# Head of a selective-scan stage: projections in a row, one gate Silu, one block's taps on GpSimd

## The diff under test

TensorE issues the four input projections one after another, then all the gates' (skip) products into another bank; ScalarE applies Silu to all four gates in one instruction. Block 1's three taps go to GpSimd, each as a scaling into a scratch tile and an addition. VectorE handles blocks 0, 2 and 3. The blocks reach the W_d1 and B/C products in the order 0, 2, 1, 3, and the last two B/C products stand behind the last W_d1 product.

```diff
@@ -1157,6 +1157,7 @@
         DX_AFTER = {1: 2, 5: 3}
         LAST_Q = (NQ - 1) * NN
         LOGS_AFTER = {2: 2, 4: 3}
+        ORDER, BY_POOL = (0, 2, 1, 3), 1
         small = Small(w["m_small"][0])
         split.slices.update(late_slices(nc, nc.sbuf_base))
         dxT = sb("m_dxT", [P, KE, NBLK, 2, P], F32R)
@@ -1206,6 +1207,7 @@
         xnT1_r, z_act, mv5_r = sem("xnT1_r"), sem("z_kept_r"), sem("mean_var5_r")
         padded, in_ps, cin_r, pad_r, gt_r, first_r, tap_r, cv_r, x2_r = (
             sem(n) for n in ("padded", "in_ps", "conv_in_r", "carried_r", "gate_r", "first_tap_r", "tap_r", "conv_r", "x2_r"))
+        gate_ps, scaled_r, pool_tap_r = (sem(n) for n in ("gate_ps", "scaled_taps_r", "pool_tap_r"))
         d1_ps, d1_r, d2_ps, z_r, az_r, ez_r, lz_r, dl_r, dx_r = (
             sem(n) for n in ("d1_ps", "d1_r", "d2_ps", "z_r", "abs_r", "exp_r", "ln_r", "delta_r", "dx_r"))
         bc_r = nm.bc_kept
@@ -1262,10 +1264,38 @@
             eng.memset(cin[:, :, 0, 0:KC - 1], 0.0).then_inc(padded, 1)
             nm.sems.clear_stale(eng)
             eng.wait_ge(w["m_small"][1], 16)
-            for e in range(KE):
+
+            def carried(e):
 
                 eng.wait_ge(cin_r, e + 2 if e else 1)
                 eng.tensor_scalar(cin[:, e, OWN, 0:KC - 1], cin[:, e, 0, P:], small.carry, None, ALU.mult).then_inc(pad_r, 1)
+
+            def scaled_tap(q):
+                return dec[:, 0, q, :].rearrange("p (h t) -> p h t", h=TT)
+
+            def scale_tap(q):
+                eng.tensor_scalar(scaled_tap(q), cin[:, BY_POOL, :, q:q + P], small.conv_w[:, BY_POOL * KC + q:BY_POOL * KC + q + 1],
+                                  None, ALU.mult).then_inc(scaled_r, 1)
+
+            def add_tap(q):
+                if q:
+                    eng.wait_ge(pool_tap_r, q)
+                else:
+                    eng.wait_ge(first_r, BY_POOL + 1)
+                eng.wait_ge(scaled_r, q + 1)
+                eng.tensor_tensor(cv[:, BY_POOL, :, :], cv[:, BY_POOL, :, :], scaled_tap(q), ALU.add).then_inc(pool_tap_r, 1)
+
+            carried(0)
+            carried(1)
+            eng.wait_ge(pad_r, 2)
+            scale_tap(0)
+            scale_tap(1)
+            carried(2)
+            scale_tap(2)
+            add_tap(0)
+            carried(3)
+            add_tap(1)
+            add_tap(2)
             eng.wait_ge(bt_r, 1)
             eng.wait_ge(diag_dve, 2)
             diagonal(eng, 2).then_inc(diag_pool, 1)
@@ -1306,25 +1336,37 @@
             for e in range(KE):
                 cols = slice(e * P, (e + 1) * P)
                 if e >= 3:
-                    eng.wait_ge(cin_r, e - 1)
-                    eng.wait_ge(gt_r, e - 2)
+                    eng.wait_ge(first_r, e - 2)
                 for k in range(KD):
                     if e == 0 and k == 1:
                         eng.wait_ge(xnT1_r, 1)
-                    eng.matmul(IN[e % 3][:, 0:S], w["m_in"][0][:, k, cols], nm.xnT[:, k, :], start=(k == 0), stop=(k == KD - 1))
+                    mm = eng.matmul(IN[e % 3][:, 0:S], w["m_in"][0][:, k, cols], nm.xnT[:, k, :], start=(k == 0), stop=(k == KD - 1))
+                mm.then_inc(in_ps, 1)
+            for e in range(KE):
                 for k in range(KD):
-                    mm = eng.matmul(IN[e % 3][:, S:S + P], w["m_skip"][0][:, k, cols], nm.xnT[:, k, OWN_T],
+                    mm = eng.matmul(TR[:, e * P:(e + 1) * P], w["m_skip"][0][:, k, e * P:(e + 1) * P], nm.xnT[:, k, OWN_T],
                                     start=(k == 0), stop=(k == KD - 1))
-                mm.then_inc(in_ps, 1)
+            mm.then_inc(gate_ps, 1)
             for name in ("m_d1", "m_bc", "m_d2"):
                 eng.wait_ge(w[name][1], 16)
-            for e in range(KE):
-                eng.wait_ge(x2_r, e + 1)
-                d1_mm = eng.matmul(D1, w["m_d1"][0][:, e, :], x2[:, e, :], start=(e == 0), stop=(e == KE - 1))
-                if e == KE - 1:
-                    d1_mm.then_inc(d1_ps, 1)
-                bc_mm = eng.matmul(BC[0:2 * NS, 0:S], w["m_bc"][0][:, e, :], x2[:, e, :], start=(e == 0), stop=(e == KE - 1))
-            bc_mm.then_inc(bc_ps, 1)
+
+            def to_delta(i):
+                e = ORDER[i]
+                eng.wait_ge(x2_r, i + 1)
+                return eng.matmul(D1, w["m_d1"][0][:, e, :], x2[:, e, :], start=(i == 0), stop=(i == KE - 1))
+
+            def to_bc(i):
+                e = ORDER[i]
+                return eng.matmul(BC[0:2 * NS, 0:S], w["m_bc"][0][:, e, :], x2[:, e, :], start=(i == 0), stop=(i == KE - 1))
+
+            to_delta(0)
+            to_bc(0)
+            to_delta(1)
+            to_bc(1)
+            to_delta(2)
+            to_delta(3).then_inc(d1_ps, 1)
+            to_bc(2)
+            to_bc(3).then_inc(bc_ps, 1)
 
             def z(e):
                 eng.matmul(Z[e], w["m_d2"][0][:, e * P:(e + 1) * P], d1[:, :], start=True, stop=True).then_inc(d2_ps, 1)
@@ -1401,6 +1443,7 @@
             z(0)
             z(1)
             eng.wait_ge(b2_r, 1)
+            eng.wait_ge(gt_r, 1)
             for k in range(NBLK):
                 mm = eng.transpose(TR[:, k * NS:(k + 1) * NS], b_twice[:, k, :, :].rearrange("p g t -> p (g t)"),
                                    nm.ident[0:NS, 0:NS])
@@ -1453,7 +1496,10 @@
             eng.activation(nm.xnT[:, 0, :], NORM_T[0][:, 0:S], ACT.Copy, scale=small.norm_w[:, 0:1]).then_inc(xnT_r, 1)
 
             def convolved(e):
-                eng.wait_ge(cv_r, e + 1)
+                if e == BY_POOL:
+                    eng.wait_ge(pool_tap_r, KC - 1)
+                else:
+                    eng.wait_ge(cv_r, max(e, 1))
                 eng.activation(x2[:, e, :], cv[:, e, :, :].rearrange("p h t -> p (h t)"), ACT.Silu,
                                bias=small.conv_b[:, e:e + 1]).then_inc(x2_r, 1)
 
@@ -1465,10 +1511,13 @@
                 if e:
                     eng.activation(cin[:, e, :, KC - 1:], rows, ACT.Copy).then_inc(cin_r, 1)
                 eng.activation(cv[:, e, :, :], rows, ACT.Copy, scale=small.conv_w[:, e * KC + KC - 1:(e + 1) * KC]).then_inc(first_r, 1)
-                eng.activation(gate[:, e, :], IN[e % 3][:, S:S + P], ACT.Silu).then_inc(gt_r, 1)
-                if e:
-                    convolved(e - 1)
-            convolved(KE - 1)
+                if e == 2:
+                    convolved(0)
+            convolved(2)
+            eng.wait_ge(gate_ps, 1)
+            eng.activation(gate[:, :, :], TR[:, :].rearrange("p (e t) -> p e t", e=KE), ACT.Silu).then_inc(gt_r, 1)
+            convolved(1)
+            convolved(3)
             eng.preload_act_table_set("natural_log_exp_and_others")
 
             def logs(e):
@@ -1560,14 +1609,14 @@
             for n in range(10, 12):
                 split.low(eng, "dve", n)
             eng.wait_ge(padded, 1)
-            for e in range(KE):
+            for i, e in enumerate((0, 2, 3)):
                 for q in range(KC - 1):
                     if q == 0:
                         eng.wait_ge(first_r, e + 1)
                         eng.wait_ge(cin_r, e + 2)
                         eng.wait_ge(pad_r, e + 1)
                     else:
-                        eng.wait_ge(tap_r, (KC - 2) * e + q)
+                        eng.wait_ge(tap_r, (KC - 2) * i + q)
                     eng.scalar_tensor_tensor(cv[:, e, :, :], cin[:, e, :, q:q + P], small.conv_w[:, e * KC + q:e * KC + q + 1],
                                              cv[:, e, :, :], ALU.mult, ALU.add).then_inc(cv_r if q == KC - 2 else tap_r, 1)
             split.low(eng, "dve", 12)
```

## The computation

```python
x = resid * rsqrt(mean(resid * resid) + eps) * norm_w     # 256 features
skip = x @ W_skip.T                                       # 512 features
x = x @ W_in.T                                            # 512 features
xc = causal depthwise convolution of x, 4 taps, + conv_b
x = silu(xc)
delta = softplus(x @ W_d1.T @ W_d2.T + b_d2)
Bt, Ct = x @ W_Bm.T, x @ W_Cm.T                           # 16 states each
h = exp(delta * A) * h + delta * x * Bt                   # step by step over 256 tokens
y = sum over the states of h * Ct, + x * W_D
out = resid + (y * silu(skip)) @ W_out.T
```

## Baseline

| what | value |
|---|---|
| time, median of 3 runs | 194.86 us (194.84 to 194.9) |
| profiled execution, its own time | 194.57 us |
| its span, slowest core | 192.8 us |
| granted TensorE clock, by core | 0.998 to 1.0 |
| busy share TensorE, VectorE, ScalarE, GpSimd | 91%, 79%, 61%, 34% |
| first projection starts, in the span | 91.25 us |
| first scan starts, in the span | 109.11 us |

### One profiled run, no edit

One profiled execution on the slowest core, in us unless ns is written; L12 is line 12 of the kernel. 1 busy time (PEld: TensorE's weight loads), 2 busy tenths in 40 slices (PEclk: granted clock), 3 DMA queues, 4 the chain that ended last, 5 costly groups with the idle time before them and its releaser, 6 DMA issues. The chain is left out here.

```text
span 192.8 us, 3668 instructions; the slowest of 8 cores (192.2 to 192.8 us)
## 1 busy us (share of the span) xinstructions
PE 176.3 (91%) x1304; PEld 154.8 (80%) x1304; DVE 152.9 (79%) x351; ACT 117.4 (61%) x253; POOL 65.5 (34%) x73
## 2 busy tenths in 40 slices
PE   7999999968889899999999888989899899999993
PEld 7887757548778699968936788989799698999993
DVE  2668589276969877978898999999999877999941
ACT  3365787984747644640577999785860069867330
POOL 5270456572210200003110399898986110000000
PEclk9999999999999999999999999999999999999999
DMA  6899999994000000000000700000605991000000
GB/s 154 247 314 330 315 334 322 353 338 166 2 0 3 0 0 0 3 0 0 2 0 2 221 0 2 3 2 0 228 21 170 281 297 69 3 0 3 0 0 27
DMA packets 5089, 20.31 MB, mean 105 GB/s; under 512 B 960, under 2 KB 1616, under 8 KB 3408
## 3 DMA queue, kind: packets, MB, share of 16 engines
q1 hardware_dynamic: 5072, 20.08, 32.5%
HBM read 19.94 MB, written 0.14 MB: 104 GB/s over the span
## 5 line engine op out<-in xcount | busy, mean ns | idle before, releaser
L1622 DVE TENSOR_TENSOR_SCAN m_h<-m_decay,m_u 128x256 f32<-128x256 f32 x64 | 37.5, 662 | 0.0
L1501 ACT ACTIVATE m_decay<-m_deltaT,m_A 128x256 f32<-128x256 f32 x64 | 26.6, 498 | 1.9 <-DVE m_h L1622 1.9
L221 DVE TENSOR_TENSOR experts_low<-experts,experts_high 128x768 fp32r<-128x768 f32 (+1 forms) x26 | 22.7, 902 | 0.0
L1361 PE MATMUL m_u<-m_b_diag,m_dxT 128*128 128x256 f32 x128 | 19.4, 294 | 3.2 <-DVE m_dxT L1587 2.1
L214 ACT ACTIVATE experts_high<-experts 128x768 fp32r<-128x768 f32 (+1 forms) x30 | 22.0, 794 | 0.0
L1361 PEld LDWEIGHTS m_u<-m_b_diag,m_dxT 128*128 128x128 f32 x128 | 16.3, 190 | 5.2 <-DVE m_h L1622 3.4
L1280 POOL TENSOR_TENSOR m_h<-m_h,m_C 128x512 f32<-128x512 f32 x15 | 19.1, 1291 | 3.6 <-DVE m_h L1622 3.6
L1376 PE MATMUL m_y<-m_h,identity 128*128 128x128 f32 x128 | 16.7, 276 | 0.1
L1376 PEld LDWEIGHTS m_y<-m_h,identity 128*128 128x128 f32 x128 | 15.4, 192 | 0.3 <-POOL m_h L1280 0.3
L1888 DVE SCALAR_TENSOR_TENSOR e_act<-e_up,e_share,e_silu 128x96 f32<-128x96 f32 (+2 forms) x34 | 8.9, 321 | 4.0 <-ACT e_silu L1825 2.3
L622 ACT ACTIVATE a_probsT<-a_scoresT 128x512 f32<-128x512 f32 x16 | 8.7, 595 | 3.4 <-PE a_scoresT L426 3.3
(11 more groups left out here) (386 smaller groups left out, 494.3 us busy)
## 6 DMA issues: line engine op xcount, KB each, us to landing
experts<-in_experts SPq DMA_DIRECT2D x9, 1152.0 KB, 14.9
f_gate<-in_f_gate SPq DMA_DIRECT2D x1, 1024.0 KB, 11.1
f_up<-in_f_up SPq DMA_DIRECT2D x1, 1024.0 KB, 13.6
f_down<-in_f_down SPq DMA_DIRECT2D x1, 1024.0 KB, 15.6
m_C<-c_scratch SPq DMA_DIRECT2D x1, 1024.0 KB, 5.4
wq<-in_wq SPq DMA_DIRECT2D x2, 256.0 KB, 4.6
wk<-in_wk SPq DMA_DIRECT2D x2, 256.0 KB, 5.7
m_in<-in_m_in SPq DMA_DIRECT2D x1, 512.0 KB, 16.8
```

Of the source, the lines that this page charges most:

```text
L221: eng.tensor_tensor(low[:, at], whole[:, at], high[:, at].bitcast(F32), ALU.subtract).then_inc({"dve": self.low_dve_r, "pool": self.low_po ...
L1361: mm = eng.matmul(U[k % 2][:, t * TB * NN:(t + 1) * TB * NN], dxT[:, e, t, a, :], M[:, q, t, :, :], start=(a == 0), stop=(a == 1))
L1501: op = eng.activation(dec[:, k % ND, n, :], delta[:, e, :], ACT.Exp, scale=A[:, at:at + 1])
L1622: op = eng.tensor_tensor_scan(hb[k % NB][:, n, :], dec[:, k % ND, n, :], ins[:, n, :], 0.0, ALU.mult, ALU.add)
```

## Timing with the edit

Run time went up by 1.6%.

| | before | after |
|---|---|---|
| time, median | 194.88 us (194.84 to 194.92) | 198.34 us |
| ratio | | 1.0165 (95% interval 1.0133 to 1.0198) |
| profiled execution, its own time | 194.57 us | 197.62 us |
| its spans by core | 192.2 to 192.8 us | 194.3 to 195.8 us |
| granted clock by core | 0.998 to 1.0 | 0.991 on cores 0, 2 and 7, 0.999 to 1.0 on the others |

The kernel became slower by 1.65%, that is 3.2 us. The median of after counts an execution in which one die ran at clocks of 0.82 to 0.88; the ratio leaves it out, and the three executions behind the ratio (197.62, 198.06 and 198.62 us) have a median of 198.06 us.

What follows compares the result with a forecast made beforehand. The head's chain up to the first W_d2 product was taken as the bound, with GpSimd and TensorE ending last; last Silus won nothing, late B/C products cost 0.3, partly given back: 194.86 + 0.2 = 195.05 us, 8 in 10 between 194.3 and 195.7.

Steps and rivals of the forecast that it cites:

- the two engines' work side by side at nearly the times of each alone: Head's taps: GpSimd operations priced at 0.85 and 0.74 us from nearest rows, a VectorE tap at 0.49.
- GpSimd's chain: Block 1's taps in the head: GpSimd ends them near 99.7 us, VectorE ends block 3 near 99.65.
- The scalings: Three added GpSimd operations for block 1's taps, with a nearest row of 0.85 us for 128x256.
- the additions: Three added GpSimd operations for block 1's taps, with a nearest row of 0.74 us for 128x256.
- the fourth carry: Carry copy on GpSimd behind a further scaling and addition, expected at 98.1 us.
- The way to slower that was named: GpSimd operations take another 0.1 us each beside VectorE's taps, additions end at 100.3, 195.6 us; slower had chance 0.30.
- The idle time of VectorE ahead of block 2: Two scalings put the third carry at 96.2 us, so VectorE idles about 1 us before block 2.
- TensorE was taken to run at one speed: Head's products: W_d1 and B/C groups counted at 0.43 to 0.63 us each, with no term for the clock.
- The first taps: VectorE's start of the convolution in the head: about 0.4 us earlier.
- The second carry: Carry copy on GpSimd in the head: near 93.8 us, where it was at 94.65 before.
- The late B/C products: Last two blocks' B/C products ahead of W_d2: it starts near 102.2 us instead of 101.86, 0.3 later.
- A shift of the head: A shift of the first W_d2 product should reach the end almost whole, as scans run nearly back to back.

## Afterwards

### Why the prediction was wrong

The prediction said 195.05 us, no measurable change; the change costs 3.2 us (1.65%). **The main cause is the move of block 1's taps to GpSimd.** With these taps put back on VectorE and all else of the change kept, the kernel took 195.18 us against 194.79 before. Their price has two parts: later Silus, 1.46 us (196.64 against 195.18, with TensorE kept busy so that its clock held), and the clock that falls while TensorE waits for them, 1.4 us (198.06 against 196.64; the intervals of the two ratios allow 0.4 to 2.4). Two steps of the prediction failed: it took the two engines' work side by side at nearly the times of each alone, and it had no term for TensorE's clock.

Point by point:

- *GpSimd's chain was expected to end at 99.7 us and VectorE's at 99.65.* They ended at 100.58 and 101.39. Two terms were mis-sized. The scalings were put at 0.85 us and took 1.19, 1.16 and 0.92; the additions, put at 0.74, took 0.96, 0.72 and 0.79. And VectorE's taps were put at 0.49 as if nobody ran beside them; beside GpSimd's additions they took up to 0.84, and the last three took 2.23 us instead of 1.47. VectorE's end, for which the last Silu waits, came 1.74 us late, and both terms are in it: the fourth carry, which stands behind the scalings and the first addition in GpSimd's list, was done at 99.03 us instead of 98.1, so that the last three taps started at 99.16, about 1.0 later than forecast, and they took 0.76 longer. With VectorE's taps cut to two columns (most of the convolution left out) the scalings took 0.93 us, the additions 0.72, and the kernel 195.12 us; such a tap took 0.22 us, and 0.77 beside an addition.
- *The way to slower that was named, GpSimd's six operations 0.1 us longer each beside the taps, with 195.6 us,* was right in kind and too small: they took 5.7 us together instead of 4.8, 0.16 more each. It left VectorE's own slowdown and the clock out.
- *The idle time of VectorE ahead of block 2* was expected at 1 us and was 1.21. That part of the argument held: two scalings stand ahead of the third carry in GpSimd's list.
- *TensorE was taken to run at one speed.* This is the step that failed by omission. After the first B/C product it waited for the second Silu, which came at 98.89 us instead of 97.19. On core 0 it was busy for 0.43 us of the 2 us from 97 us on, at clock 1.00, and its clock was 0.68 in the next 2 us and 0.50 (1.2 GHz) in the stretch 101 to 103; on core 2 four B/C instructions took 1.92 us, and 1.05 on a core whose clock held. In the profiled execution 3 of 8 cores fell, in the two others behind the ratio 7 and 6, and the slowest core sets the time. Eight idle products in the wait brought all cores back to 0.998 or more.
- *The first taps were to start 0.4 us earlier* as the gates' products no longer stand between the projections. They didn't: 94.13 us against 94.15, in both kernels 0.7 us behind the instruction ahead of them on VectorE. The second carry did come earlier, as predicted (done at 94.05, against 94.95). With the projections in a row, one gate Silu and the new block order alone, the kernel took 194.79 us, the same as before.
- *The late B/C products were to cost 0.3 us* (102.2 against 101.86; the sum then took 0.2). They cost 0.39 where VectorE makes all taps (195.18 against 194.79). With GpSimd's taps and the idle products in place the last two Silus stand 0.81 us apart, and there the old order of the B/C products changed nothing (196.64 both).
- *A shift of the head was to reach the end almost whole.* It did: 39.2 us from the first scan's start to the last's, before and after, on every core; the first scan came 3.2 us later on core 2 (109.1 to 112.3), and its span grew by 3.0.

The sum by the runs: projections and gates 0.0, late B/C products 0.39, later Silus by GpSimd's taps 1.46, the clock 1.4; together 3.25 us, where 198.06 - 194.88 = 3.18 was measured.

The Trainium skill, "SBUF — State Buffer", section "Who interferes with whom", says that a VectorE instruction with two inputs in SBUF contends with a GpSimd instruction that reads SBUF, and that the order of issue decides which of them waits. A tap has two such inputs. The trace agrees for a tap that starts inside an addition (0.84 and 0.83 us) and for a GpSimd instruction that starts inside a tap (1.19 us for a scaling, 0.92 where VectorE was idle). It doesn't for a tap that starts well inside a scaling: the second and third tap took 0.50 and 0.48 us while scalings ran, as before the change (0.52 and 0.48), and there the measurement decides.

The Trainium skill, "TensorE: Matmul & The Clock Gate", section "Why this matters for your kernels", advises against long idle gaps of TensorE between bursts of products, as they bring throughput drops in mid-kernel. The trace agrees that idle time lowers the clock, and short gaps were enough on some cores: on core 2 TensorE had been idle for 1.73 us ahead of the second Silu's product and for 0.48 ahead of the third's before it fell. Keeping TensorE busy there gave 1.4 us back.

### What to carry to other kernels

Work moved from a busy engine to an idle one is priced by its time next to the other engine's work and by what then waits: here nine taps beside six GpSimd operations ended 1.35 us later than twelve taps alone (101.39 against 100.04). Before such a move, look at what TensorE does meanwhile; if its own wait grows, count the products behind it at half clock on the slowest core, or fill the wait with idle products. That takes back the clock's part alone: with them the kernel was still 1.85 us above the one before. And of several edits made at once, time each alone: here the projections in a row, the single gate Silu and the new order were together worth nothing, the late B/C products cost 0.39 us, and GpSimd's taps cost the rest.

### What the runs showed of the hardware that was not expected

- A VectorE tap beside a GpSimd addition ends just behind it: one of 128x2, 0.22 us by itself, started 0.02 us ahead of an addition of 0.72, took 0.77 and ended 0.03 us after it; full taps of 0.48 that started inside additions took 0.84 and 0.83 and ended 0.28 us after them.
- A GpSimd instruction that starts inside a full VectorE tap takes longer the more of the tap is left: with 0.47 us left a scaling took 1.19, with 0.36 left 1.16, with 0.15 left 0.94, and 0.92 while VectorE was idle. All eight cores show it.
- A full tap that started well inside a scaling was not held: 0.50 and 0.48 us, against 0.52 and 0.48 before the change.
- Whether the clock falls differs from core to core in the same execution at nearly the same idle time: with 0.65 us busy of the 2.00 from 97 us on core 3 kept 1.00, with 0.72 core 2 fell to 0.50 in a later stretch.
- VectorE's first tap starts 0.69 to 0.71 us behind the instruction ahead of it in all of these kernels, though with the projections in a row what it needs from ScalarE and GpSimd came earlier (the first carry began at 92.87 us against 93.33 before). The cause stays open.
